# Four-head attention: six weighing rounds in two runs of three instead of three runs of two, and the queries split in bulk

### What is the reference?

```python
Q = (nx @ Wq.T).reshape(B, S, H, dk).transpose(0, 2, 1, 3)   # H = 4, dk = 32
Kc = nx @ Wkc.T
Vc = nx @ Wvc.T
scores = jnp.einsum('bhsd,btd->bhst', Q, Kc) * scale
attn = jax.nn.softmax(scores, axis=-1)
out = jnp.einsum('bhst,btd->bhsd', attn, Vc)
```

### What was edited?

`ROUND_SLOT` moves the rounds: 0, 1 and 2 behind slot 11, and 3, 4 and 5 behind slot 3 of the next tile. The queries are no longer split a tile at a time: in the chunk stage ScalarE writes the high half of four tiles at once into `xnT`, GpSimd overwrites it with the remainder, and the query tile is then filled by ScalarE alone, with one activation that writes the high half twice and one that copies the remainder. VectorE's subtraction for each tile is gone. The diff, with the matching waits on TensorE:

```diff
-ROUND_SLOT = (8, 8, 14, 14, 19, 19)
+ROUND_SLOT = (11, 11, 11, 19, 19, 19)
...
-                  9: [("kaT", 1), ("qkv", 6), ("product", 0), ("product", 1)],
-                  10: [("v1", 3), ("qkv", 7)], 11: [("kaT", 2), ("cross", 0), ("product", 2), ("split", 3)],
+                  9: [("kaT", 1), ("qkv", 6), ("product", 0), ("product", 1), ("qlow", 0)],
+                  10: [("v1", 3), ("qkv", 7), ("qlow", 1)],
+                  11: [("kaT", 2), ("cross", 0), ("product", 2), ("split", 3), ("qlow", 2)],
...
-                  13: [("cross", 2), ("query", 0), ("weighted", 1), ("added1", 0)],
+                  13: [("cross", 2), ("query", 0), ("weighted", 1), ("added1", 0), ("qlow", 3)],
...
+            def low_queries(g):
+
+                pool.wait_ge(q_high_ready, g + 1)
+                low = xnT[:, tokens(g)].rearrange("p (t d) -> p t d", t=TG)
+                pool.tensor_tensor(low.bitcast(F32R), qkv[:, each_group[g], 0:D], low, ALU.subtract).then_inc(q_low_ready, 1)
...
-            def query_tile(i, parity):
-
-                q = at(qkv, i)[:, 0:D].rearrange("p (h d) -> p h d", h=HM)
-                dve.wait_ge(q_high_ready, i + 1)
-                dve.tensor_tensor(qtile2[:, parity, :, 2 * DM:3 * DM].bitcast(F32R), q, qtile2[:, parity, :, 0:DM],
-                                  ALU.subtract).then_inc(q_low_ready, 1)
...
-                    if t == SPLIT_SLOT and still(i, 2):
-                        query_tile(i + 2, parity)
...
+            def rounded_queries(g):
+
+                act.wait_ge(xsum_ready, 1)
+                act.wait_ge(f_filled, max(fill_of["qkv", 2 * g + 1], fill_of["v1", g]) + 1)
+                act.wait_ge(f_drained, drained_by["qkv", 2 * g + 1])
+                act.activation(xnT[:, tokens(g)].rearrange("p (t d) -> p t d", t=TG).bitcast(F32R), qkv[:, each_group[g], 0:D],
+                               ACT.Copy).then_inc(q_high_ready, 1)
...
-                q = at(qkv, i)[:, 0:D].rearrange("p (h d) -> p h d", h=HM)
-                act.activation(qtile2[:, parity, :, 0:DM].bitcast(F32R), q, ACT.Copy).then_inc(q_high_ready, 1)
-                act.activation(qtile2[:, parity, :, DM:2 * DM].bitcast(F32R), q, ACT.Copy).then_inc(tile_ready, 1)
+                q = qkv[:, i, 0:D].rearrange("p (h d) -> p h d", h=HM)
+                act.activation(qtile2[:, parity, :, 0:2 * DM].bitcast(F32R).rearrange("p h (x d) -> p h x d", x=2),
+                               q.unsqueeze(2).broadcast_to([P, HM, 2, DM]), ACT.Copy).then_inc(tile_ready, 1)
+                act.wait_ge(q_low_ready, i // TG + 1)
+                act.activation(qtile2[:, parity, :, 2 * DM:3 * DM].bitcast(F32R),
+                               xnT[:, P * i:P * (i + 1)].rearrange("p (h d) -> p h d", h=HM), ACT.Copy).then_inc(tile_ready, 1)
...
             def turn_queries(i, parity, first=False):
 
-                pe.wait_ge(tile_ready, i + 1)
-                pe.wait_ge(q_low_ready, i + 1)
+                pe.wait_ge(tile_ready, 2 * (i + 1))
```

More of the change, by code:

```diff
@@ L717, in cross_weighted @@
                 pool.tensor_tensor(c_, c_, v_, ALU.add).then_inc(cv_ready, 1)
-            steps = dict(expand=expand_keys, split=split_keys, product=cross_product, weighted=cross_weighted, added1=cross_added)
+            steps = dict(expand=expand_keys, split=split_keys, qlow=low_queries, product=cross_product, weighted=cross_weighted, added1=cross_added)
             for stage, i in chunk_order:
@@ L1058, in cut_maximum @@
                 dve.wait_ge(mx_read, i * MU + MU)
-                dve.wait_ge(tile_ready, i + 1)
+                dve.wait_ge(tile_ready, 2 * (i + 1))
                 dve.tensor_reduce(negm[:, :], mxp[:, :, :], AX.X, ALU.max, negate=True).then_inc(m_step, 1)
@@ L1097, in _ @@
                          chunk_max=chunk_max, chunk_difference=chunk_difference, chunk_out=chunk_out,
-                         query_tile=lambda i: query_tile(i, i % 2), max0=lambda u: maximum(0, u))
+                         max0=lambda u: maximum(0, u))
             for stage, i in chunk_order[:-1]:
@@ L1517, in _ @@
             act.wait_ge(s_w1, 80)
-            steps = dict(k1=keys1, v1=values1, qkv=projected1, cross=cross, query=first_queries,
+            steps = dict(qlow=rounded_queries, k1=keys1, v1=values1, qkv=projected1, cross=cross, query=first_queries,
                          query_tile=lambda i: query_tile(i, i, first=True),
@@ L1533, in outputs_turned @@
                 act.wait_ge(omT_filled, g + 1)
+                act.wait_ge(tile_ready, 2 * TG * (g + 1))
                 act.activation(xnT[:, tokens(g)], bank(7), ACT.Copy).then_inc(omT_ready, 1)
```

### What does the profiler show before the change?

One profiled execution on the slowest core, in us unless ns is written; L12 is line 12 of the kernel. 1 busy time (PEld: TensorE's weight loads), 2 busy tenths in 40 slices (PEclk: granted clock), 3 DMA queues, 4 the chain that ended last, 5 costly groups with the idle time before them and its releaser, 6 DMA issues.

```text
span 686.0 us, 12554 instructions
## 1 busy us (share of the span) xinstructions
PE 611.4 (89%) x4496; PEld 409.5 (60%) x4497; DVE 485.2 (71%) x1144; ACT 355.5 (52%) x718; POOL 348.6 (51%) x361
## 2 busy tenths in 40 slices
PE   4876899967975899987899999999999999999996
PEld 2554689845753456645555555455555553588885
DVE  5764244424947488778877779888888883788996
ACT  2633455323664455453476677676666656433221
POOL 6507200073405531461478877888787777623311
PEclk9999999988997899999899999999999999999999
DMA  9701012210000000000000000000000000000101
GB/s 293 308 1 55 23 48 61 60 48 16 1 0 1 1 2 2 3 1 2 1 0 1 1 1 1 1 0 1 1 1 1 1 0 1 1 1 0 32 1 31
DMA packets 16616, 17.32 MB, mean 25 GB/s; under 512 B 1712, under 2 KB 15024, under 8 KB 16176
## 3 DMA queue, kind: packets, MB, share of 16 engines
q1 hardware_dynamic: 15536, 14.49, 6.4%
q0 software_dynamic: 1024, 2.10, 1.0%
HBM read 11.34 MB, written 5.24 MB: 24 GB/s over the span
## 4 chain that ended last, share of the span: by engine, by line
PE 72%; DVE 14%; ACT 4%; issue 3%; another core or an unknown queue 3%; DMA 2%; POOL 1%; SPq 0%; DVEq 0%; ACTq 0%
PE ps L1985 13%; PE ps L1975 10%; PE ps L1965 8%; PE ps L2113 4%; PE ps L1721 4%; PE ps L1704 4%; DVE region L1053 3%; PE ps L1769 3%; PE ps L2103 2%; PE ps L2105 2%; PE ps L2104 2%; PE ps L1878 2%; PE ps L1759 2%; PE ps L1894 1%
## 5 line engine op out<-in xcount | busy, mean ns | idle before, releaser
L1053 DVE TENSOR_REDUCE region<-ps 128x1 f32<-128x512 f32 x256 | 160.6, 682 | 38.6 <-PE ps L1965 38.2
L1495 ACT ACTIVATE region<-ps 128x512 f32<-128x512 f32 x256 | 138.2, 600 | 60.3 <-PE ps L1975 60.2
L732 POOL TENSOR_TENSOR region<-region 128x512 f32<-128x512 f32 x80 | 109.0, 1364 | 42.4 <-ACT region L1495 39.0
L1975 PE MATMUL ps<-qmr,kr 98*128 98x512 f32 x256 | 111.7, 441 | 2.6 <-ACT region L1495 1.8
L1965 PE MATMUL ps<-kr,qmr 96*128 96x512 f32 x256 | 102.8, 411 | 2.0 <-DVE region L1053 1.3
L1985 PE MATMUL ps<-region 128*32 128x512 f32 x512 | 94.5, 616 | 0.0
L1992 PE MATMUL ps<-region,ones 128*32 128x512 f32 x192 | 94.3, 614 | 0.0
L737 POOL TENSOR_TENSOR region<-region 128x512 f32<-128x512 f32 x64 | 82.1, 1282 | 11.8 <-ACT region L1495 7.9
L1975 PEld LDWEIGHTS ps<-qmr,kr 98*128 98x128 f32 x256 | 48.7, 191 | 54.8 <-issue 28.9
L1721 PE MATMUL ps<-region 128*128 128x128 f32 x272 | 41.1, 301 | 24.6 <-ACT region L1353 19.0
L1965 PEld LDWEIGHTS ps<-kr,qmr 96*128 96x128 f32 x256 | 49.0, 193 | 15.6 <-DVE region L1053 9.0
(11 more groups left out here) (282 smaller groups left out, 1223.5 us busy)
## 6 DMA issues: line engine op xcount, KB each, us to landing
region<-in_w SPq DMA_DIRECT2D x2, 2048.0 KB, 13.1
slots_in<-zeros SPq DMA_DIRECT2D x1, 1536.0 KB, 9.4
region<-slots_in SPq DMA_DIRECT2D x6, 256.0 KB, 2.8
slots_out<-og SPq DMA_DIRECT2D x6, 256.0 KB, 2.4
e<-in_e SPq DMA_DIRECT2D x1, 1152.0 KB, 15.7
x<-in_x SPq DMA_DIRECT2D x4, 256.0 KB, 3.6
out<-y SPq DMA_DIRECT2D x3, 256.0 KB, 2.3
e<-in_e SPq DMA_DIRECT2D x1, 576.0 KB, 16.8
```

The source lines that it names most:

```text
L732: ins = pool.tensor_tensor(o, held(tiles[0]), held(tiles[1]), ALU.add)
L1053: dve.tensor_reduce(mxp[:, u // HM, u % HM:u % HM + 1], bank(b), AX.X, ALU.max).then_inc(mx_read, 1)
L1495: act.activation(pm[:, t // 2, t % 2 * HM * P:(t % 2 + 1) * HM * P], bank(SCORE_BANKS[n % 3]), ACT.Exp, scale=SCM).then_inc(p_whole, 1)
L1975: pe.matmul(bank(SCORE_BANKS[n % 3]), kr[0:M_ROWS, t * P:(t + 1) * P], qr[0:M_ROWS, parity, :], start=True, stop=True).then_inc(st_filled, 1)
```

### How fast was the old version?

| | |
|---|---|
| median of 3 runs | 693.79 us (692.96 to 695.79) |
| the profiled execution, its own time | 689.38 us, span 686.0 us |
| busy over the span | PE 89%, DVE 71%, ACT 52%, POOL 51% |
| stretch 350 to 370 us | PE 20.00 us, DVE 15.05, ACT 13.75, POOL 15.90 |
| stretch 410 to 430 us | PE 20.00 us, DVE 17.86, ACT 14.06, POOL 15.50 |
| L1053, DVE maximum of a bank, mean of one | 682 ns (x256) |
| L1495, ACT exponential of a bank, mean of one | 600 ns (x256) |
| L1092, DVE query remainder, mean of one in 300 to 500 us | 605 ns (x13) |
| L1060, L1062, L1064, DVE cutting the maxima, means there | 170, 379, 450 ns |

### Did it help?

The edit cost 1.3% of the run time.

The changed kernel took 702.13 us (median of 10 runs, 694.75 to 702.63), the kernel before 691.86 us (median of 10, 687.19 to 695.79). The ratio is 1.0133, 95% interval 1.0095 to 1.017: about 9 us slower. The profiled execution took 701.34 us, with a span of 699.2 us.

The account below looks back on a forecast made before the run. TensorE was taken to bound the four-head stage. From 693.8 us, minus 5 for runs, plus 10.5 for longer stretches and 0.5, gave 699.8, taken as 699 us for VectorE's lighter load; range 688 to 707.

Parts of the forecast that it names:

- What the fewer runs save: Four-head stage, TensorE: one entry into and exit from a weighing run fewer per tile, 0.32 us, about 5 us over 16 tiles.
- What the longer stretches cost: Four-head stage: TensorE waits 0.5 us in slots 4 to 11, 0.3 us in 12 to 3; about 10.5 us over 13 tiles.
- The query split: Chunk stage: ScalarE's copies and GpSimd's subtractions mostly covered, up to 1 us; VectorE's lighter load gives a little back.
- The rival, that three banks absorb the stretches: Four-head stage: waits under 0.1 us, the 5 us for runs remain, 689 us; faster by over 0.5% given 0.25.

### Why was the prediction right, and where its sizes were off?

The forecast was slower, 699 us, and the measured time is 702.13 us, slower by 1.33%. The slowdown itself was forecast at about 5 us and came to about 9, as the kernel before came out at 691.86 us and not 693.8. The main cause is the one forecast: in eight slots without a weighing run TensorE outruns the three PSUM banks of scores and of maxima, and waits for ScalarE's exponentials and VectorE's cutting of the maxima, which a run at slot 8 had covered. It is shown by moving the slots alone in the kernel before (ratio 1.0131, 1.0053 to 1.0208, with the stage's steps as in the changed kernel). It is shown again by moving two instructions in their queues, the query copy behind one exponential and the turning of the maxima behind the run: with the slots as changed, that kernel takes 0.9969 (0.9928 to 1.001) of the time before.

- **What the fewer runs save.** Forecast 0.32 us a tile, about 5 us. The trace agrees on the tile. In the kernel with those two instructions moved, the time from slot 8's scores to slot 10's fell by 2.04 us, and that from slot 14's to the next tile's by as much. Two rounds are 1.72 us of each, so each run that went was worth 0.32 us besides, and the new run at slot 11 cost 0.28 us. That leaves about 0.35 us a tile.
- **What the longer stretches cost.** Forecast 0.5 us for slots 4 to 11 and 0.3 us for slots 12 to 3, over 13 tiles 10.5 us. Measured in an ordinary tile: 0.39 us at slot 8 (ScalarE: its query copy stands ahead of an exponential) with some 0.1 us in the step behind it, 0.21 us at slot 11 (the cut), and 0.33 us at slot 2, where by the trace VectorE reads the turned output ahead of a maximum. That is about 1.0 us against 0.8 us. The forecast had the waits of slots 4 to 11 end at the same point; they stand one behind the other. With the first two removed, an ordinary tile is back at 15.86 us and not lower: what the fewer runs save, slot 2 takes.
- **The balance of the first fourteen tiles, in part luck.** The forecast's 10.5 minus 5 is near the +5.0 us measured from the stage's first scores to those of its fifteenth tile. But an ordinary tile lost 0.74 us and not 0.48. Two things hid it. One round of 0.86 us moved behind that stretch. And the tiles of 17.4 us, the seventh and the eleventh, became 0.13 to 0.17 us shorter by the change, since a wait of 0.48 us for a maximum at slot 13, which the old order had there, is gone:

```profile
439.51 0.50 PE L1965 MATMUL ps<-kr,qmr 96*128 96x512 f32 x1 [0.48 <-DVE region L1053]
```

- **The step that was missed: the end of the stage.** The forecast had no term for the last two tiles. There the change cost 4.4 us in the profiled pair, 40.2 against 35.8 us. Of these, 0.86 us are the round that moved there. In the fifteenth tile TensorE stood 1.58 us for VectorE's cutting of the maxima, against about 0.2 us in an ordinary one, and behind the last scores it stood 0.43 us for GpSimd's sum. Half clock lasted longer as well: the granted clock over this part was 0.87 against 0.90, which for 40.2 and 35.8 us at two levels is 10.5 against 7.2 us at 1.2 GHz, up to 1.6 us more. That share is not the change's for certain: with the slots alone moved the granted clock was 0.91, and the part took 38.0 us, 2.2 more than before. With the turning of the maxima put behind the run, the wait of 1.58 us was gone.

```profile
603.68 0.62 PE L2001 MATMUL ps<-region,ones 128*32 128x512 f32 x1 [0.43 <-POOL region L744]
```

- **The query split.** Forecast up to 1 us of cost in the chunk stage and a little given back by VectorE. Measured 0.3 us less there, and with the old slots and the bulk split the kernel is at 1.0009 (0.998 to 1.0039) of before. VectorE's 14.3 us less of work were off the path.
- **The rival, that three banks absorb the stretches (689 us)**, fell: the waits are 0.2 to 0.4 us each, not under 0.1 us.
- **GpSimd as the pace.** It waits 41.8 us for weighing rounds to free its three partial sums, which looks alarming. With the two instructions moved it still waits 32.7 us, in a kernel as fast as the one before. It did matter in another way: its sums stretch VectorE's cutting.

A small cast of VectorE (128x4 numbers) took 1.11 us with a sum of 1.27 us started 0.19 us ahead, and 0.17 us alone; in the changed kernel each cast that met a sum ended 0.03 us behind it. The Trainium skill, "SBUF — State Buffer", "SBUF: two separate sides", says that GpSimd and a VectorE instruction in a two-port mode, such as an fp32 copy within SBUF, or with two SBUF inputs take a shared port pair in turn, each for its whole instruction. By that rule a small cast waits out a whole sum, and the traces agree.

### What carries over to other kernels?

A run of other work in the middle of a producer's stretch is also slack: before merging two such runs, write down for each consumer what it must finish within the longer stretch, its small one-off jobs included, and check it against the number of buffers. If a merge costs, look first at the order in the queues: two instructions moved by one place gave back the 9 us (ratio 1.0133 to 0.9969). Undo waits in pairs when they stand in a row, since removing the first alone may only feed the second; here the query copy moved alone left the kernel at 1.0183 and the wait behind it larger. And count the drain behind the last tile apart from the tiles.

### What was not expected of the hardware?

A VectorE cast of 128x4 numbers took 170, 540 or 1110 ns by when it met GpSimd's 1.28 us sum of 128x512: begun within a sum, it ended just behind it, however small it was. With the query copy moved, an exponential that ended earlier started that sum earlier, and TensorE's wait for the cut went from about 0.2 to 1.0 us in ordinary tiles: speeding up one engine slowed another through a third.
